# Weighted values by four heads at a time, norms applied by ScalarE, and another order of the attention's queues

**Trace summary.** How to read it: one execution, slowest core, us unless ns; L and a number is a source line. 1 busy time by engine, 2 the same in 40 slices (tenths; PEclk the granted TensorE clock), 3 DMA queues, 4 the chain that set the end, 5 groups by cost and what they waited for, 6 DMA issues and landing times. The chain is left out here.

```text
span 2151.6 us, 35149 instructions
## 1 busy us (share of the span) xinstructions
PE 1967.8 (91%) x13798; PEld 1660.7 (77%) x13798; DVE 1477.7 (69%) x2847; ACT 779.8 (36%) x1548; POOL 634.8 (30%) x459
## 2 busy tenths in 40 slices
PE   4799999999999999899999999699988988989997
PEld 3477777777877878789999999577777777767886
DVE  4788888888888886555555555378866885785653
ACT  3544444444444443222222222244544435122332
POOL 1433333333333333000000000277765640002553
PEclk7699999999999999999999999899999997999999
DMA  4211111111111113222222221454544434325674
GB/s 123 74 61 60 60 60 60 60 60 60 66 63 63 66 51 101 86 88 99 99 98 97 97 96 58 164 175 126 176 130 127 137 131 148 118 79 177 151 180 67
DMA packets 111750, 214.64 MB, mean 100 GB/s; under 512 B 14242, under 2 KB 34786, under 8 KB 110562
## 3 DMA queue, kind: packets, MB, share of 16 engines
q1 hardware_dynamic: 104194, 195.30, 27.1%
q0 software_dynamic: 7392, 17.11, 3.9%
HBM read 136.11 MB, written 76.34 MB: 99 GB/s over the span
## 5 line engine op out<-in xcount | busy, mean ns | idle before, releaser
L1344 PE MATMUL psum<-kv,toep 128*128 128x288 f32 x1280 | 325.3, 416 | 42.3 <-ACT yx L1392 26.5
L1344 PEld LDWEIGHTS psum<-kv,toep 128*128 128x128 f32 x1280 | 247.3, 195 | 117.6 <-ACT yx L1392 32.1
L162 PE MATMUL psum<-xn_t_h,w_gate_h 128*128 128x256 f32 x768 | 232.9, 303 | 1.8 <-DVE x_all L316 1.8
L1011 POOL TENSOR_SCALAR_AFFINE_SELECT operands<-operands 128x512 f32<-128x512 f32 x128 | 94.5, 738 | 437.1 <-ACT operands L744 437.1
L164 PE MATMUL psum<-xn_t_h,w_gate_l 128*128 128x256 f32 x768 | 217.4, 283 | 0.0
L163 PE MATMUL psum<-xn_t_l,w_gate_h 128*128 128x256 f32 x768 | 217.4, 283 | 0.0
L163 PE MATMUL psum<-xn_t_l,w_up_h 128*128 128x256 f32 x768 | 217.3, 283 | 0.0
L162 PE MATMUL psum<-xn_t_h,w_up_h 128*128 128x256 f32 x768 | 217.3, 283 | 0.0
L164 PE MATMUL psum<-xn_t_h,w_up_l 128*128 128x256 f32 x768 | 216.6, 282 | 0.0
L269 ACT ACTIVATE th<-psum 128x256 f32<-128x256 f32 x192 | 73.8, 385 | 382.6 <-PE psum L164 382.5
L159 POOL TENSOR_TENSOR rstd<-rstd,minus_half 128x2 f32<-128x2 f32 x48 | 33.5, 697 | 576.6 <-DVE rstd L155 576.6
(11 more groups left out here) (300 smaller groups left out, 4896.2 us busy)
## 6 DMA issues: line engine op xcount, KB each, us to landing
toep<-ssm_padded_scratch SPq DMA_DIRECT2D x64, 256.0 KB, 3.5
kx<-in_ctx_pairs SPq DMA_DIRECT2D x32, 384.0 KB, 4.2
x_scratch<-x_all SPq DMA_DIRECT2D x21, 512.0 KB, 2.8
x_all<-in_x SPq DMA_DIRECT2D x16, 512.0 KB, 4.0
operands<-in_ctx_t SPq DMA_DIRECT2D x16, 512.0 KB, 4.9
xn_t_scratch<-xn_t_h SPq DMA_DIRECT2D x16, 512.0 KB, 2.7
xn_t_scratch<-xn_t_l SPq DMA_DIRECT2D x16, 512.0 KB, 3.6
xn_t_h<-xn_t_scratch SPq DMA_DIRECT2D x16, 512.0 KB, 3.6
```

Of the source, the lines that this page charges most:

```text
L162: pe.run.matmul(out, lhs[0], rhs[0], start=first, stop=False)
L1011: pool.run.affine_select(out=diag, in_=diag, compare_op=ALU.is_ge, fill=0.0, base=0, pattern=[[0, 2], [0, 2], [1, P]], channel_multiplier= ...
L1344: ins = pe.run.matmul(out, w[:, (o - k) * P:(o - k + 1) * P], pairs, start=(k == 0), stop=(k == o))
```

**Starting point.**

| what | value |
|---|---|
| time, median of 3 | 2154.54 us (2154.3 to 2158.41) |
| the profiled execution | 2153.64 us, span 2151.6 us |
| mean granted TensorE clock | 0.956 |
| PE busy | 1967.8 us, 91% |
| DVE busy | 1477.7 us, 69% |
| ACT busy | 779.8 us, 36% |
| POOL busy | 634.8 us, 30% |

**Computes.**

```python
q, k, v = layernorm(x), ctx, ctx                   # x: (16, 256, 512)
ig, fg = cat(q, k, v) @ Wi + bi, cat(q, k, v) @ Wf + bf
log_f_cum = cumsum(log_sigmoid(fg))
log_D = tril(log_f_cum[s] - log_f_cum[t]) + ig[t]
D = exp(log_D - max(log_D))
C = (q_h @ k_h.T) / sqrt(32) * D                   # 256 x 256 for each head
n = maximum(abs(C.sum(-1)), exp(-max(log_D)))
h = (C / (n + 1e-6)) @ v_h
hn = (h - mean(h)) * rsqrt(var(h) + 1e-6) * ln_scale   # per head of 32
x = x + hn
x = x + grouped_experts(layernorm(x))              # 8 groups, 192 inner columns each
x = x + convolution_attention(ctx, ctx, layernorm(x))
x = x + shared_and_routed_experts(layernorm(x))
```

**Patch.**

- Weighted values: four heads (a quad) instead of two at a time, in four column tiles of 32. The column of ones takes the place of the last value of each head. As a head's values less their mean sum to zero, the last one is minus the sum of the 31 others; a matrix, unfold, makes it while h is turned (a product with unfold in place of a transpose), with 33 columns a head.
- e_t has four buffers instead of three; the second step of a quad, not each step, is followed by its product.
- The rows of x are normalised by ScalarE (scale and bias) instead of VectorE; VectorE negates the mean and GpSimd multiplies it by the inverse deviation.
- The power for the heads' norms on GpSimd (spread) is made in two halves; the values are made behind the parts of the decays.
- The slots are in another order, and those of the last two rounds (b = B and B + 1) are of their own; the first weights' loads have stages of their own in the list; some banks differ.

```diff
@@ norm_statistics, norm_inverse @@
-def norm_statistics(src, n, at=0):
+def norm_statistics(src, n, at=0, shift=None):
     for i in range(n):
...
     dve.settle(ins)
+    if shift is not None:
+        dve.run.tensor_scalar(shift[:, at:at + n], mv[:, at:at + n, 0], -1.0, None, ALU.mult)
     dve.run.tensor_scalar(rstd[:, at:at + n], mv[:, at:at + n, 1], EPS_LN, None, ALU.add).then_inc(ln_variance, 1)
-def norm_inverse(n, nth, at=0):
+def norm_inverse(n, nth, at=0, shift=None):
     pool.wait_ge(ln_variance, nth)
-    pool.run.tensor_tensor(rstd[:, at:at + n], rstd[:, at:at + n], minus_half[:, 0:n], ALU.pow).then_inc(ln_inverse, 1)
+    ins = pool.run.tensor_tensor(rstd[:, at:at + n], rstd[:, at:at + n], minus_half[:, 0:n], ALU.pow)
+    if shift is not None:
+        pool.settle(ins)
+        ins = pool.run.tensor_tensor(shift[:, at:at + n], shift[:, at:at + n], rstd[:, at:at + n], ALU.mult)
+    ins.then_inc(ln_inverse, 1)
...
@@ buffers @@
-        spare = sb1("operands", [P, 4 * CB + 2 * VB + 3 * EB + XB])
+        CB, VB, EB = KT * S, ST * NH * DH, 2 * 3 * P
+        spare = sb1("operands", [P, 4 * CB + 2 * VB + 4 * EB + XB])
...
-        v_flat = [spare[:, 4 * CB + i * VB:4 * CB + (i + 1) * VB] for i in range(2)]
-        v_tok = [a[:, 0:ST * NH * VW].rearrange("p (t h c) -> p t h c", t=ST, h=NH) for a in v_flat]
+        v_tok = [spare[:, 4 * CB + i * VB:4 * CB + (i + 1) * VB].rearrange("p (t h c) -> p t h c", t=ST, h=NH)
+                 for i in range(2)]
+        unfold = sb1("unfold", [P, 4, VW])
...
-        e_t = [spare[:, late_at + i * EB:late_at + (i + 1) * EB].rearrange("p (j c) -> p j c", j=2) for i in range(3)]
-        xq = spare[:, late_at + 3 * EB:late_at + 3 * EB + XB].rearrange("p (t d) -> p t d", t=ST)
+        e_t = [spare[:, late_at + i * EB:late_at + (i + 1) * EB].rearrange("p (j c) -> p j c", j=2) for i in range(4)]
+        xq = spare[:, late_at + 4 * EB:late_at + 4 * EB + XB].rearrange("p (t d) -> p t d", t=ST)
...
@@ operands, slots, order, banks @@
                     ("turn_query", b, 1), ("setup", b), ("sum_values", b), ("gates", b), ("gates_log", b),
-                    ("values", b), ("decays", b), ("parts", b), ("setup_router", b), ("norms", b), ("rows", b)]
+                    ("decays", b), ("parts", b), ("values", b), ("setup_router", b), ("norms", b), ("rows", b)]
...
             a, e, f, o = b, b - 1, b - 2, b + 1
-            yield [("step", a, 0), ("turn_h", e, 7), ("sums", e), ("gate_up", f, 0), ("turn_shares", f), ("load", o)]
-            yield [("step", a, 1), ("share", f, 0), ("spread", e), ("gate_low", f, 0), ("gate_up", f, 1),
-                   ("share", f, 1)]
-            yield [("step", a, 2), ("weighted", a, 0), ("load_values", o), ("normalise_x", o), ("gate_low", f, 1),
-                   ("gate_up", f, 2), ("share", f, 2), ("turn_h", a, 0)]
-            yield [("step", a, 3), ("weighted", a, 1), ("apply_x", o), ("gate_low", f, 2), ("gate_up", f, 3),
-                   ("share", f, 3), ("turn_h", a, 1), ("residual", e)]
-            yield [("step", a, 4), ("weighted", a, 2), ("turn_query", o, 0), ("gate_low", f, 3), ("gate_up", f, 4),
-                   ("share", f, 4), ("statistics", e), ("turn_h", a, 2), ("turn_query", o, 1)]
-            yield [("step", a, 5), ("weighted", a, 3), ("gates", o), ("gate_low", f, 4), ("normalise", e),
-                   ("gate_up", f, 5), ("share", f, 5), ("turn_h", a, 3)]
-            yield [("step", a, 6), ("weighted", a, 4), ("gate_low", f, 5), ("gates_log", o), ("turn_x", e, 0),
-                   ("turn_x", e, 1), ("turn_h", a, 4), ("sum_values", o), ("decays", o)]
-            yield [("step", a, 7), ("weighted", a, 5), ("values", o), ("down", f, 0), ("router", e), ("turn_h", a, 5),
-                   ("parts", o)]
-            yield [("step", a, 8), ("weighted", a, 6), ("norms", o), ("logits", e), ("down", f, 1), ("store_x2", f),
-                   ("turn_h", a, 6), ("rows", o), ("shares", e)]
-            yield [("weighted", a, 7)]
+            if b > B:
+                yield [("shares", f), ("gate_up", f, 0)]
+                yield [("gate_up", f, 1), ("turn_shares", f), ("share", f, 0), ("gate_low", f, 0), ("share", f, 1)]
+            else:
+                yield [("step", a, 0), ("turn_h", e, 3), ("sums", e), ("gate_up", f, 0), ("turn_shares", f), ("load", o)]
+                yield [("step", a, 1), ("share", f, 0), ("gate_low", f, 0), ("spread", e, 0), ("gate_up", f, 1),
+                       ("share", f, 1)]
+            yield [("step", a, 2), ("normalise_x", o), ("spread", e, 1), ("load_values", o), ("gate_low", f, 1),
+                   ("gate_up", f, 2), ("share", f, 2)]
+            yield [("step", a, 3), ("weighted", a, 0), ("apply_x", o), ("gate_low", f, 2), ("gate_up", f, 3),
+                   ("share", f, 3), ("residual", e)]
+            yield [("step", a, 4), ("turn_query", o, 0), ("gate_low", f, 3), ("gate_up", f, 4), ("share", f, 4),
+                   ("statistics", e), ("turn_h", a, 0), ("turn_query", o, 1)]
+            yield [("step", a, 5), ("weighted", a, 1), ("gates", o), ("gate_low", f, 4)]
+            if b >= B:
+                yield [("gate_up", f, 5), ("share", f, 5), ("gate_low", f, 5), ("normalise", e), ("down", f, 0),
+                       ("turn_x", e, 0), ("turn_x", e, 1), ("down", f, 1), ("store_x2", f), ("router", e), ("logits", e)]
+                return
+            yield [("step", a, 6), ("normalise", e), ("sum_values", o), ("gate_up", f, 5), ("share", f, 5),
+                   ("turn_h", a, 1), ("gates_log", o), ("decays", o)]
+            yield [("step", a, 7), ("turn_x", e, 0), ("turn_x", e, 1), ("weighted", a, 2), ("gate_low", f, 5),
+                   ("parts", o), ("values", o), ("down", f, 0), ("router", e)]
+            yield [("step", a, 8), ("norms", o), ("logits", e), ("down", f, 1), ("store_x2", f), ("turn_h", a, 2),
+                   ("rows", o), ("shares", e)]
+            yield [("weighted", a, 3)]
+        PIECES1 = GH + JH // PER
         order = operands(0)
...
                 for stage in slot:
-                    if b == B + 1 and stage[0] == "down" and stage[2] == 0:
-                        order += [("weights2", i) for i in range(GH)]
                     if 0 <= stage[1] < B:
+                        if stage[0] == "down" and b == B + 1:
+                            order += [("weights2", i) for i in range(stage[2] * GH // 2, (stage[2] + 1) * GH // 2)]
                         order.append(stage)
-                if b < 2 and n % 2 and 3 * b + n // 2 < GH + JH // PER and n < 6:
-                    order.append(("weights", 3 * b + n // 2))
+                piece = 3 * b + n // 2
+                if b < 2 and n == 0 and not piece:
+                    order.append(("load_weights", 0))
+                if b < 2 and n % 2 and piece < PIECES1 and n < 6:
+                    order.append(("weights", piece))
+                    if piece + 1 < PIECES1:
+                        order.append(("load_weights", piece + 1))
...
             if name in ("turn_query", "turn_x"):
-                banks.plan((name, b, at[0]), (7, 5)[at[0]] if name == "turn_x" else 6)
+                banks.plan((name, b, at[0]), (7, 4 if b == B - 1 else 6)[at[0]] if name == "turn_x" else 6)
             elif name in ("gates", "norms", "rows"):
...
             elif name == "down":
-                plan_down(b, 0, at[0])
+                banks.plan((name, b, 0, at[0]), 5 + at[0] * (b >= B - 2))
             if name in ("normalise_x", "statistics"):
...
             if n >= 0:
-                bank, filled, emptied, m = banks.at("weighted", n % PAIRS, n // PAIRS)
+                bank, filled, emptied, m = banks.at("weighted", n % PAIRS // 2, n // PAIRS)
                 engine.wait_ge(filled, m + 1)
...
@@ tensor_attention @@
                 elif name == "weighted":
-                    p = at[0]
-                    bank, filled, emptied, n = banks.at(name, p, b)
+                    g = at[0]
+                    bank, filled, emptied, n = banks.at(name, g, b)
                     pe.wait_ge(emptied, n)
                     pe.wait_ge(values_ready, b + 1)
-                    pe.wait_ge(scored, b * PAIRS + p + 1)
-                    c = e_t[(b * PAIRS + p) % 3]
+                    pe.wait_ge(scored, b * PAIRS + 2 * g + 2)
                     for tt in range(ST):
-                        for j in range(2):
-                            at_ = (tt * NH + 2 * p + j) * VW
-                            rows_ = blocks(c[:, j, :], tt)
-                            ins = pe.run.matmul(bank_t[bank][j * GROUP:(j + 1) * GROUP, tt * P:S],
-                                                v_flat[b % 2][:, at_:at_ + GROUP], rows_,
-                                                start=(tt == 0), stop=(tt == ST - 1), tile_position=(0, j * GROUP))
+                        for j in range(4):
```

(120 more changed lines are left out.)

**Forecast.** TensorE was taken to set the pace while attention runs beside the grouped layer. Savings of 44 + 8 + 8 + 4 less 14 us of new waits gave 50 us less, 2104 us, 8 times in 10 between 2078 and 2138.

**Outcome.** The kernel now needs 2.9% less time.

The changed kernel takes 2094.46 us (median of 4, 2089.57 to 2096.73) against 2154.42 us before (median of 4); the ratio is 0.9708, with a 95% interval of 0.9689 to 0.9727, 60 us less. The profiled execution took 2089.57 us and has a span of 2087.3 us. PE is busy 1906.0 us (91%), DVE 1394.3 (67%), ACT 802.6 (38%), POOL 645.0 (31%); the mean granted clock is 0.962.

The account below looks back on a forecast made before the run.

Parts of the forecast that it names:

- TensorE sets the pace: Attention beside the first half of the grouped layer: TensorE limits, 190.62 of 200 us busy against VectorE's 167.50, with few waits.
- VectorE's relief: Norms' application moved to ScalarE: 4 x 0.53 us a batch off VectorE, leaving it near 42 of 49 us; TensorE's work not shortened.
- The size of a quad: Weighted values on TensorE: 0.90 us a quad against 0.80 a pair, saving 2.8 us a batch, 44 us in 16.
- The turns of h: Turning h on TensorE, four instead of eight a batch: 0.5 us a batch less, 8 us in all.
- The wait for h_t: TensorE's wait at bank 4: with half as many crossings, 8 of 21.7 us taken as gone.
- New waits: VectorE at about 86% and longer slots without weighted values bring new waits, put at 14 us against the gain.
- The end: Reordered end of the stage: attacks waits of 8.4 and 4.6 us, of which 4 us were counted as saved.
- The strongest rival: VectorE's chain late in each step costs 64 us, load-bound tiles save 15 instead of 44: 2183 us; slower overall 0.07.

**Why the prediction was right, and where its terms missed.**

The prediction said 2104 us with a range of 2078 to 2138; the kernel takes 2094.5, against 2154.4 before. It reasoned that TensorE sets the pace while the attention runs beside the grouped layer, and summed 44 us for the weighted values, 8 for the turns of h, 8 for waits on bank 4 and 4 at the end, less 14 of new waits: 50 us. Measured are 60. The direction and the main cause were right. Four of the five sizes missed, three of them by a factor of two or more, and that the sum came near is in part luck: more waits were lost than counted, and more new ones came. (2.8 us a batch in 16 is 45 us, not 44; this changes nothing.)

"Steady batches" are the twelve from the third batch's squares of h to the fifteenth's, 628.39 us before and 588.22 after.

- Main cause. Four heads at a time for the weighted values, together with the new steady order of slots, carry the change. With these two kept, and the norms on VectorE, GpSimd's added waits left out and the last two rounds as before, the kernel took 2119.7 us: 34 of the 60 us. That kernel keeps a part of VectorE's relief (one operation at 0.41 us in place of 1.96 a batch, by its place in the list), but the whole relief put into the kernel before brought only 7 us. Over the steady batches TensorE was busy 43.5 us less (600.95 to 557.43), and the time fell by 40.2 us. The instructions of the weighted values went from 83.64 to 41.17 us there. The Trainium skill, "TensorE: Matmul & The Clock Gate", Part 3, says that small products in distinct tiles of the array run at the same time. The trace agrees, with 16 instructions in four column tiles in 0.86 us where 8 in two took 0.87.
- The size of a quad. The prediction took 0.90 us a quad, somewhat over a pair's 0.80, and 44 us in all. A quad takes 0.78 from start to next start, no more than a pair: 3.3 us a batch, 52 in 16. By the busy time of these instructions it is 3.54 us a batch, 57 in 16; this and the turns of h (next) come to 49 us in twelve batches, where TensorE's whole busy time fell by 43.5, so part of them overlapped with their neighbours.
- The turns of h, four in place of eight a batch, were put at 8 us. In the steady batches they went from 37.4 to 30.7 us, 9 us in 16.
- The wait for h_t, the turned heads' copy by which ScalarE frees bank 4. The prediction took 8 of 21.7 us as gone, for half as many crossings of bank 4. All of it went (19.7 us in the steady batches), because the wait wasn't one of crossings: one copy a batch stood behind a table load of 1.28 us, a logarithm and two casts in ScalarE's queue, and in the changed kernel the copy runs before the table load. With VectorE's relief put into the kernel before, in its old order, the wait was still there, 21.9 us. The new place was not tried with pairs; that it alone ends the wait is read from the traces.
- New waits. They were put at 14 us for all batches. TensorE's idle time in the steady batches is 30.8 us, after 27.4: the wait for h_t went, and about 23 us of waits for VectorE came, an estimate of 31 in 16 batches from these rows. This is why TensorE's 43.5 us of work, and not that and the wait besides, are the gain. With the weighted values issued twice, 31 us more work cost only 17.8 us: after the change TensorE and VectorE's chain share the pace, which "TensorE sets the pace" leaves out. The prediction gave VectorE's busy share of 86% as a reason for the new waits; the share came out at 78% (38.3 of 49.0 us) and the waits were still twice as long. With 23 us more of VectorE's busy time they did not change (30.7 against 30.8 us of idle time), so its busy share alone doesn't make them.
- VectorE's relief was said not to shorten TensorE's work, and its worth was not put in numbers. Norms put back on VectorE cost 5.6 us, and GpSimd's added waits left out 4.4 us, neither clear of the measurement; both together in the kernel before brought 7 us. That GpSimd held two operations of VectorE to 2.14 and 1.96 us, where they take 0.41 in the changed kernel, stood in the trace and was not read. In the changed kernel such a collision cost nothing in a steady batch: with one of them back, VectorE was busy 23 us more, and the stretch took 588.16 against 588.22 us. The norms on VectorE cost 5.4 us there, and by the clock: five of the twelve batches took 50.1 us, each with some 3 us at 1.2 GHz, and six of the others 48.96.
- The end. Here the step failed most: 4 us were counted of waits of 8.4 and 4.6 us. The end took 17.8 us less in the profile, and with the order, the banks and the weights' splits of the last two rounds put back alone the kernel took 15.8 us more. TensorE's idle time fell from 16.3 to 4.1 us there; the other 5.6 us are busy time that shrank while the granted clock was 1.00 in place of 0.92, which the prediction left out. The second down product of a batch had waited 6.5 us for VectorE to empty the bank it shared with the first. That emptying stood behind eight operations that make the low parts of the second half's weights (splits), 7 us of VectorE's queue. A turn of normalised rows had waited 4.6 us for VectorE, which did the norm's statistics, the norm and three operations of the grouped layer (866.8 to 871.7 us). In both places TensorE's clock fell to 1.2 GHz: the granted clock was 0.50 from 870 to 875 us and from 917 to 923.
- The strongest rival put 2183 us on four tiles bound by weight loads and on a wait of 0.5 us more in each of the eight steps of a batch. It is refuted: the loads of the weighted values took 20.03 us in the steady batches in place of 46.66, a quad took a pair's time, and the wait for the product of scores and mask (e_t) is 4.7 us in place of 6.3. Waits for VectorE did grow by half of what the rival asked in these batches (some 24 us of 48), but each comes once a batch and not at every step.

What stays open is how much of the 34 us belongs to the halved work alone; the quads weren't tried in the old order of slots, nor pairs in the new one. One bound stands: TensorE was busy 600.95 us in the steady batches before, more than the whole 588.22 us they take now (some 3 us of the 600.95 came of the slower clock), so no order of slots could have given this time without less work. With the work issued twice the steady batch was 50.50 us, between 49.02 and 52.37. If the 0.57 us lost for each us added there held over the whole way back, the 42.5 us saved on the weighted values would be 24 of the 40.2 us (an estimate), and the slots' order and the lost wait for h_t the rest. The 10 us less ahead of the steady batches can't be told from the spread: in the changed kernel and its variants these began between 161.6 and 171.5 us, against 173.1 before, and at 167.3 in the kernel before with VectorE's relief.

**What to carry to other kernels.**

Where products leave the array's columns unused, try more of them side by side: here sixteen instructions in four column tiles took 0.78 us where eight in two took 0.80. A wait of TensorE is read from the queue of the engine that ends it. Twice here the operation that frees a bank stood behind work that TensorE didn't need yet: a table load and casts on ScalarE (1.65 us a batch), eight splits on VectorE (6.5 us, once). When the limiting engine's work is cut, look for the second one: only part of each further us is then gained (0.57 here). At the end of the pipeline, where stages run out, waits cost their own time (12 us here) and then a slower clock on top (5.6 us).

**What the runs showed of the hardware.**

- A small operation of VectorE that started 0.1 us into a large product of GpSimd ended with it: 2.14 us for 32 elements a partition, both at 437.9 us. It took 0.41 us beside a GpSimd operation of 0.64 us and 0.22 with none beside it. The Trainium skill, "GPSIMD Engine Reference", section 1 (Specifications), says that GpSimd shares its SBUF interfaces with VectorE, with contention for VectorE instructions that have two SBUF inputs; the trace agrees, as the two operations stretched most (2.14 and 1.96 us) have two inputs in SBUF, one of them the same tensor twice.
- A wait of 1.65 to 1.7 us once a batch was followed by some 3 us at 1.2 GHz in only every third batch of the kernel before (intervals of 52.1, 52.1 and 52.9 us; the granted clock is 0.50 from 419 to 421 us, behind a wait that ended at 417.1). That is about 3 of the 40.2 us of the steady gain. With the norms on VectorE, the waits were 1.7 us on average, the longest 2.1, and five of twelve intervals were 50.1 us instead of 49.0. With the weighted values issued twice the longest was 1.4 us, and in the changed kernel it is 1.0: both show a granted clock of 1.00 over all twelve.
- The power on GpSimd takes 5.54 us for 32 elements a partition and 2.90 for 16, so that halving it (spread) moves nearly the same time, 5.80 us, into two pieces.
